# When a tile's four result scatters are released, and which landed stores are looked for

**Profile.** How to read it: one execution, slowest core, us unless ns; L and a number is a source line. 1 busy time by engine, 2 the same in 40 slices (tenths; PEclk the granted TensorE clock), 3 DMA queues, 4 the chain that set the end, 5 groups by cost and what they waited for, 6 DMA issues and landing times.

```text
span 840.7 us, 21864 instructions
## 1 busy us (share of the span) xinstructions
PE 809.8 (96%) x6216; PEld 757.5 (90%) x6216; DVE 676.7 (80%) x3001; ACT 472.7 (56%) x1050; POOL 584.9 (70%) x739
## 2 busy tenths in 40 slices
PE   8999999999999999999999899999999999999980
PEld 7999999999999999999999778888888888888870
DVE  6688888888887888888889898888878887888760
ACT  3433543444434433443443587888788878887860
POOL 1377887787878877877887776666566566665576
PEclk9999999999999999999999999999999999999995
DMA  9554454445444554455440778788888888888821
GB/s 264 184 183 147 146 208 167 145 170 183 165 170 146 183 181 153 147 185 185 145 142 29 251 225 308 244 296 299 282 306 299 290 286 284 298 303 301 301 87 34
DMA packets 75597, 174.88 MB, mean 208 GB/s; under 512 B 11378, under 2 KB 50059, under 8 KB 61202
## 3 DMA queue, kind: packets, MB, share of 16 engines
q1 hardware_dynamic: 61438, 147.34, 50.4%
q0 software_dynamic: 12960, 26.26, 9.5%
q10 hardware_dynamic: 1140, 0.65, 0.3%
HBM read 77.91 MB, written 28.84 MB: 127 GB/s over the span
## 4 chain that ended last, share of the span: by engine, by line
PE 86%; issue 4%; POOL 3%; DVE 3%; DMA 3%; ACT 1%; SPq 1%; POOLq 0%; ACTq 0%; DVEq 0%
PE ps_h L528 20%; PE ps_oo L551 6%; PE ps_bu L612 5%; PE ps_h L529 5%; PE ps_oo L554 5%; PE ps_oo L553 5%; PE ps_oo L688 4%; PE ps_oo L685 4%; PE ps_oo L686 4%; PE ps_bu L617 3%; PE ps_ut L587 2%; PE ps_rank L717 2%; PE ps_h L708 2%; POOL out L1651 2%; DMA out<-xm,place_i 2%
## 5 line engine op out<-in xcount | busy, mean ns | idle before, releaser
L1651 POOL DMA_INDIRECT out<-xm,place_i x208 | 202.5, 974 | 123.8 <-DMA out<-xm,place_i 71.3
L1514 POOL DMA_INDIRECT lists<-rows,dest x197 | 197.4, 1002 | 55.1 <-issue 47.5
L824 ACT ACTIVATE u_b<-h_b,nmr,rs 128x128 f32<-128x128 f32 x197 | 81.3, 483 | 247.4 <-DVE nmr L1132 247.4
L528 PE MATMUL ps_h<-wm,xm 128*128 128x128 f32 x1568 | 207.4, 275 | 1.6 <-DMA xm<-x_main 1.4
L528 PEld LDWEIGHTS ps_h<-wm,xm 128*128 128x128 f32 x1568 | 191.1, 192 | 2.1 <-DMA xm<-x_main 1.8
L1498 POOL TENSOR_TENSOR rows<-ve,half_t 128x8 f32<-128x8 f32 (+1 forms) x50 | 82.2, 1644 | 4.2
L1460 DVE TENSOR_TENSOR hidden<-ps_ht,hidden 128x512 fp32r<-128x512 f32 x52 | 35.9, 691 | 56.5 <-ACT ps_ht L906 56.2
L529 PE MATMUL ps_h<-wt,xt 85*128 85x128 f32 x392 | 75.8, 274 | 0.0
L1460 DVE TENSOR_TENSOR hidden<-ps_bu,hidden 128x512 fp32r<-128x512 f32 x104 | 71.3, 686 | 1.3 <-ACT ps_bu L906 0.3
L905 ACT ACTIVATE hidden<-ps_bu 128x512 fp32r<-128x512 f32 x104 | 61.9, 595 | 9.2 <-PE ps_bu L688 6.5
L688 PE MATMUL ps_oo<-hidden,w_t 128*128 128x512 f32 x156 | 62.2, 399 | 0.6 <-DVE hidden L1460 0.6
(11 more groups left out here) (304 smaller groups left out, 2268.4 us busy)
## 6 DMA issues: line engine op xcount, KB each, us to landing
w_t<-w_all SPq DMA_DIRECT2D x65, 1024.0 KB, 5.3
xm<-x_main SPq DMA_DIRECT2D x47, 1024.0 KB
xm<-lists SPq DMA_DIRECT2D x39, 264.0 KB, 5.3
xt<-x_tail SPq DMA_DIRECT2D x49, 160.0 KB
xm<-lists SPq DMA_DIRECT2D x26, 132.0 KB, 3.1
out<-xm,place_i POOLq DMA_INDIRECT x208
lists<-rows,dest POOLq DMA_INDIRECT x197, 3.8
raw<-w SPq DMA_DIRECT2D x12, 256.0 KB, 5.1
```

The costliest lines, as they stand in the source:

```text
L528: pe.matmul(ps_h[:, rows_t], xm[:, XSLOT[q], c, rows_t], wm[:, c, :], start=(c == 0), stop=False)
L824: last = act.activation(u_b[:, t, :], h_b[:, XSLOT[slot(q, 1)], t, :], ACT.Identity, bias=nmr1[:, t:t + 1], scale=rs1[:, t:t + 1])
L1514: pool.indirect_dma_start(out=lists, out_offset=bass.IndirectOffsetOnAxis(ap=dest[:, qs, t:t + 1], axis=0), in_=rows[:, qs, t, R_H:R_H + L ...
L1651: pool.indirect_dma_start(out=out, out_offset=bass.IndirectOffsetOnAxis(ap=place_i[:, v, j:j + 1], axis=0), in_=res[:, v, j, :], in_offset ...
```

**Old kernel.**

- time, median of 3 runs: 843.27 us (842.88 to 843.63)
- the profiled execution: 842.55 us, its span 840.7 us
- PE busy, whole span: 809.8 us (96%)
- PE busy, 600 to 800 us: 200.00 of 200.00 us, granted clock 1.00
- PE busy, 800 to 841 us: 16.98 us
- GpSimd busy, 600 to 800 us: 118.66 us
- output scatters (L1651): 208, 974 ns each
- DMA engines, 700 to 800 us: 84% busy, 296 GB/s

**Task.**

```python
h = tok(x)                                  # (128, 197, 128)
h = h + s5(layernorm(h))                    # complex diagonal recurrence over the tokens
# experts: token n goes to e = argmax(probs), gate1 = p1 / (p1 + p2 + 1e-9)
hidden = gelu(einsum('ebcd,edh->ebch', layernorm(expert_in) * gamma, w1))
expert_out = einsum('ebch,ehd->ebcd', hidden, w2)
h = h + einsum('ebcd,bnec->bnd', expert_out, combine)   # combine carries gate1
```

**Modification.**

`quartered` takes the place of `last_parts`. In every tile each of the first three quarters of the combination counts up `quartered` and the last one counts up `combined`, and each scatter waits for its own quarter. GpSimd looks for landed stores ahead of the first scatter of a tile (no longer between the second and the third), and looks for the tile two before it (no longer one before). The number that the combination waits for in `results_left` is as it was.

```diff
@@ combine (VectorE)
-                    if isinstance(k, int) and k == NT - 1:
-                        one.then_inc(last_parts, 1)
-                    elif j == TJ - 1:
+                    if j == TJ - 1:
                         one.then_inc(combined, 1)
+                    else:
+                        one.then_inc(quartered, 1)
@@ store_tile (GpSimd)
                 fixed = isinstance(k, int)
-                last = fixed and k == NT - 1
                 pool.wait_ge(placei_ready, k + 1)
-                if not last:
-                    pool.wait_ge(combined, k + 1)
                 pool.sem_inc(pool_passed, 1)
+                if not (fixed and k < 2):
+
+                    pool.wait_ge(stored[(v - 2) % V], (g if v < 2 else g + 1) * (16 * TJ))
+                    pool.sem_inc(results_left, 1)
                 for j in range(TJ):
-                    if last:
-                        pool.wait_ge(last_parts, j + 1)
+                    if j == TJ - 1:
+                        pool.wait_ge(combined, k + 1)
+                    else:
+                        pool.wait_ge(quartered, k * (TJ - 1) + (j + 1))
+                    pool.sem_inc(pool_passed, 1)
                     pool.indirect_dma_start(
                         out=out, out_offset=bass.IndirectOffsetOnAxis(ap=place_i[:, v, j:j + 1], axis=0),
                         in_=res[:, v, j, :], in_offset=None,
                         bounds_check=NTOK - 1, oob_is_err=False).then_inc(stored[v], 16)
-                    if j == 1 and not (fixed and k == 0):
-
-                        pool.wait_ge(stored[(v - 1) % V], (g if v < 1 else g + 1) * (16 * TJ))
-                        pool.sem_inc(results_left, 1)
```

More of the change, by code:

```diff
@@ L283, in build @@
         stored = [sem(f"stored{v}") for v in range(V)]
-        results_left, last_parts = sem("results_left"), sem("last_parts")
+        results_left, quartered = sem("results_left"), sem("quartered")
         block = ctx.enter_context(nc.Block())
```

**Predicted.** GpSimd's scatter backlog, kept by waits for landed stores, was taken to bound the kernel. Caught up, the span would end at 825.7 instead of 840.7 us: 843.3 - 15 = 828.3 us, 8 in 10 between 826.0 and 833.0.

**After the run.** New time over old: 0.9831, so faster.

The kernel after takes 829.06 us (median, 828.83 to 829.81) against 843.45 us for the kernel before in the same comparison: ratio 0.9831, 95% interval 0.9814 to 0.9849, so 1.7% faster, clear of the noise. Its profiled execution has a span of 828.0 us, 12.7 us shorter than the 840.7 of before. The executions that were profiled took 842.55 and 829.81 us, the quickest on record of the kernel before and the slowest of the kernel after, so their spans differ by less than the medians, which are 14.4 us apart.

A forecast was written before the change was run, and what follows sets the result against it.

The forecast's parts named there:

- The end is GpSimd's backlog, not TensorE: End of the expert stage: VectorE combines the last tile by 818.82 us; GpSimd's scatters, about fifteen microseconds behind, set the end.
- The backlog stays because of waits for landings, and a landing needs more than three scatters' time: GpSimd stood still 32 times for landings, 66.4 us in all; the worst took 7.1 us against three pitches, 3.8 us.
- With five pitches, 6.4 us, for a landing no wait is longer than about 1 us: GpSimd's look two tiles back, ahead of the first scatter: waits of up to 3.6 us shrink to at most about 1.
- With GpSimd caught up, the last scatter starts at 822.1 us and the span ends at 825.7: Last tile: first scatter near 818.3 us, three pitches bring the fourth to 822.1, and 3.64 more end the span at 825.7.
- In all, 15 us off the median, 828.3 us: Whole kernel: with GpSimd's backlog caught up, 843.3 - 15 = 828.3 us; faster 0.93.
- The last scatter takes 3.64 us to the end of the span: Kernel's end: the span ended 3.64 us after the last scatter's start at 837.06 us; the same 3.64 was forecast after.
- The added waits and counts hide in the gap between scatters: GpSimd's scatters: the added waits and counts between them should hide in the 0.30 us gap.
- Quarter release matters only at the end: VectorE almost never released a scatter, so quarter release matters only in the last tile, its first scatter starting near 818.3 us.
- The way to a slower end, VectorE held up by a report that comes later: GpSimd's later report holds up VectorE and TensorE: one pitch for five tiles adds 6 us, 849 us; slower 0.04.

**Why the prediction was right, and where its sizes were off.**

The cause of the gain is how far back GpSimd looks for landed stores: with the tile just before, it stood still in tile after tile for stores that were still on their way, and so carried a backlog of scatters to the end. Changing the distance alone in the kernel before, two tiles back in place of one and everything else left, took it from 843.89 to 830.56 us; changing the release by quarters alone left it at 844.44 us; and the new kernel with only the distance put back to one tile took 969.11 us.

- *The end is GpSimd's backlog, not TensorE.* Right. Before, GpSimd was 20 to 23 us behind VectorE's cast of places from the plan until tile 45 and ended 25.1 us after the last cast; now it ends 11.2 us after it. The stretch of the 52 tiles did not change, 327.3 and 327.4 us.
- *The backlog stays because of waits for landings, and a landing needs more than three scatters' time.* Right. The pauses ahead of third scatters, 72.5 us in the kernel before, fall to the bare gaps of 14.5 in the kernel after, and the backlog shrinks by 1.3 us a tile, for which over 1 was forecast.
- *With five pitches, 6.4 us, for a landing no wait is longer than about 1 us* (a pitch is the 1.28 us from one scatter's start to the next one's). Somewhat too good. The slowest landing had been put at 7.1 us from two rows, and that holds for every pause of the kernel before from tile 4 on (31 landings, 4.0 to 7.1 us). One in the kernel after was longer: a tile's fourth scatter starts at 578.92 and the scatter behind the look for it only at 587.18, 8.26 us later, with 2.17 us idle ahead of it where 0.30 is usual. The profile names VectorE there, but VectorE had cast that tile's places at 579.83, over 7 us before, and in the kernel before with the look two tiles back at its old place, which gives a landing seven pitches, no pause stands at that tile. It cost nothing, as GpSimd had some thirty tiles left to catch up in.
- *With GpSimd caught up, the last scatter starts at 822.1 us and the span ends at 825.7.* 2.3 us too early: it started at 824.32 and the span ended at 828.0. VectorE's last combination came 1.22 us later than in the profile before (818.92 for 817.70), about the 1.1 us by which the first tile did; the mixing stage ahead of it is not touched by the change, and in the profiles of four variants of the kernel the first cast also came anywhere from 488.4 to 490.0 us. The other 1.0 is a term that was sized too small: the last tile's first scatter had been put at 818.3, 0.6 us behind the start of that combination, and it started 1.57 us behind it, at 820.49. Two things give that, and the runs do not take them apart. First, where GpSimd stood waiting for the combination (tiles 20 to 50 of the kernel after), its first scatter started 1.22 to 1.60 us behind the combination's start, once 1.83, though the first quarter takes only 0.34; this alone would give 820.1 to 820.5. Second, the last two combinations start 5.06 us apart (813.86 and 818.92) and four scatters take 5.1, so eight scatters stand in a row from 815.38 on, and GpSimd was busy with the tile before until 820.18.
- *In all, 15 us off the median, 828.3 us.* Only 0.8 too low, and in part by luck: the 15 were worked out in the trace of one execution, which took 842.55 us, and were taken off a median of 843.3. The two traces differ by 12.7 us, the medians by 14.4.
- *The last scatter takes 3.64 us to the end of the span.* Measured 3.68.
- *The added waits and counts hide in the gap between scatters.* Right: scatters still follow each other every 1.28 us, with the same 0.30 between.
- *Quarter release matters only at the end.* Right: on top of the look for older stores it brought the last scatter 0.88 us nearer to the last cast. The time went from 829.97 to 829.06 us, though single runs of the two kernels overlap.
- *The way to a slower end, VectorE held up by a report that comes later.* It did not happen: in the kernel after no row of the expert stage shows VectorE waiting for GpSimd. It is a real way, though. In the kernel of 969.11 us, with the look one tile back ahead of the scatters, VectorE waited 86.2 us for GpSimd's report.

**What to carry to other kernels.**

An engine that issues transfers and also checks that they have landed should look for transfers so old that they have surely landed; count the distance in issues, times the pitch of one, and hold it against the slowest landing of the busy stage, not the usual one. Looking further back also reports a buffer free later; with six buffers that held up nothing here. An engine with spare time in every tile can still stay behind to the very end if something makes it wait in every tile, so follow its backlog tile by tile, from where it arises. Where a wait has several conditions, believe the place of the pause and a count of the tiles before the name that the profile gives.

**What the runs showed that was not expected.**

The landing of one 64 KB scatter varies much. In the variant with the look one tile back ahead of the scatters, GpSimd waited at each tile for the scatter just before. From the start of a tile's last scatter to the next one's start it took 3.05 us at the quiet end (963.03 to 966.08), and 8.04 and 3.62 us in the busy stage (706.56 to 714.60, 718.42 to 722.04). Of the 48 such stretches from tile 4 on, 20 took less than 4.5 us, with the DMA engines 42% busy on average, and 28 took more, up to 8.78, with 77%. So long landings and busy DMA engines go together; but some short ones fell where the engines were 66% busy, and the cause is not shown.

The Trainium skill, in "DMA: Bandwidth & Descriptors", section "Anatomy of one DMA — SWDGE (gpsimd) path", gives a fixed cost of about 2.0 us and bytes at 436 GB/s for a DMA that GpSimd issues, an estimate of 2.15 us for 64 KB. The trace comes near it only at the quiet end, and only without the 0.97 us in which GpSimd makes the scatter: 3.05 less 0.97 is 2.08, while that section counts the making of descriptors within the fixed cost. In the busy stage the 8.04 leave 7.07, more than three times the estimate.

In the kernel before the backlog was 19.7 to 23.0 us at every tile from 3 to 45, far steadier than the single waits, which went from nothing to 3.9 us. So GpSimd, with its pauses, kept TensorE's pace almost exactly. If the landings followed the weight loads, which TensorE paces, that would do it, but no run took that apart; it stays open.
